# VectorE splits half of x before it waits for h, and the first two units are staged anew

### What is the reference?

```python
h = einsum('bdc,cid->bci', x, W1) + b1            # 512 -> 128 for each channel
h = relu((h - m1) * (g1 * rsqrt(v1 + 1e-5)) + be1)
y = einsum('bci,cdi->bcd', h, W2) + b2            # 128 -> 512 for each channel
y = (y - m2) * (g2 * rsqrt(v2 + 1e-5)) + be2
out = sigmoid(transpose(y, (0, 2, 1)))
```

### Which lines change?

Four things are changed. In each iteration VectorE now splits the first half of x of unit k+3 ahead of the wait for h of unit k+1, and the second half behind the split of h, as before. At the start, one array, packed from the inputs ahead of the launch, brings the parameters of channels 0 and 1, the first-layer weights of channel 0 and x of unit 0 in two transfers of the SyncE queue, where there were four of ScalarE's queue and several of SyncE's. GpSimd does one normalization pass for both first channels, and every pass has fewer steps (the factor -0.5 is multiplied in once). Units 0 and 1 are split in quarters of 512 columns, ScalarE loads its table ahead of the data and makes the high part of channel 0's second-layer weights, and the first layer 2 runs its four high products first, then the four with the low part of h, then the four with the low part of the weights.

```diff
-WARMUPS = 8
-NORM_STEPS = 15
...
+WARMUPS = 7
+FIRST_STEPS = 13
+NORM_STEPS = 14
...
+        lead_raw = sb("lead_raw", [P, LP + HALVES * LEAD_PART])
...
-                        sp.wait_ge(x_split, HALVES * (unit - X_SLOTS))
+                        sp.wait_ge(x_split, HALVES * (unit - X_SLOTS - 1))
...
-            for n in range(2):
-                sp.dma_start(w_raw[:, 0, W0_PARTS[n]], weights[0, :, W0_PARTS[n]])\
-                    .then_inc(w0_loaded[n], DMA)
-            sp.dma_start(par[:, 0:W_SLOTS, :, :], params[:, 0:W_SLOTS, :, :]).then_inc(par_first, DMA)
-            sp.dma_start(x_raw[:, 1, half_cols(0)], x[1, :, half_cols(0)]).then_inc(x1_loaded[0], DMA)
-            sp.dma_start(w_raw[:, 0, W0_PARTS[2]], weights[0, :, W0_PARTS[2]]).then_inc(w0_loaded[2], DMA)
-            sp.dma_start(x_raw[:, 1, half_cols(1)], x[1, :, half_cols(1)]).then_inc(x1_loaded[1], DMA)
+            first = slice(0, LP + LEAD_PART)
+            second = slice(LP + LEAD_PART, LP + HALVES * LEAD_PART)
+            sp.dma_start(lead_raw[:, first], lead[:, first]).then_inc(lead_loaded[0], DMA)
+            sp.dma_start(lead_raw[:, second], lead[:, second]).then_inc(lead_loaded[1], DMA)
+            for n in range(HALVES):
+                sp.dma_start(x_raw[:, 1, half_cols(n)], x[1, :, half_cols(n)]).then_inc(x1_loaded[n], DMA)
+            sp.dma_start(w_raw[:, 0, FW:], weights[0, :, FW:]).then_inc(w0_loaded, DMA)
             load_x(2, 2)
             load_x(3, 3)
             load_weights(1, 1)
+            load_x(4, 0)
             sp.dma_start(par[:, W_SLOTS:, :, :], params[:, W_SLOTS:, :, :]).then_inc(par_rest, DMA)
-            sp.wait_ge(x0_split, J)
-            load_x(4, 0)
-            sp.wait_ge(x_split, HALVES)
+            sp.wait_ge(first_x_split, 2 * J)
             load_x(5, 1)
...
-                b, gamma, beta, mean, var = (par_now[:, slot, n, :] for n in range(KINDS))
-                scale, bias = (norm_now[:, slot, n, :] for n in range(2))
-                v, r, f = veps[:, slot, :], rinv[:, slot, :], fix[:, slot, :]
-                step(pool.tensor_copy(par_now[:, slot:slot + 1, :, :], par[:, bass.ds(channel, 1), :, :]))
+
+                b, gamma, beta, mean, var = (kinds[:, :, n, :] for n in range(KINDS))
+                scale, bias = (norm_now[:, slots, n, :] for n in range(2))
+                v, r, f = veps[:, slots, :], rinv[:, slots, :], fix[:, slots, :]
+                eps, minus_half, three_halves = (consts[:, n, slots, :] for n in range(3))
                 step(pool.tensor_tensor(v, var, eps, ALU.add))
                 step(pool.tensor_tensor(r, v, minus_half, ALU.pow))
+                step(pool.tensor_tensor(v, v, minus_half, ALU.mult))
                 for _ in range(2):
 
                     step(pool.tensor_tensor(f, r, r, ALU.mult))
                     step(pool.tensor_tensor(f, f, v, ALU.mult))
-                    step(pool.tensor_tensor(f, f, minus_half, ALU.mult))
                     step(pool.tensor_tensor(f, f, three_halves, ALU.add))
                     step(pool.tensor_tensor(r, r, f, ALU.mult))
                 if free is not None:
...
-                    set_norm(channel, slot, channel, J * Q * (channel - W_SLOTS + 1))
-
-            eps, minus_half, three_halves = (consts[:, n, :] for n in range(3))
-            for tile, value in ((eps, EPS), (minus_half, -0.5), (three_halves, 1.5)):
-                pool.memset(tile, value).then_inc(consts_set, 1)
+                    at = FIRST_STEPS + NORM_STEPS * (channel - W_SLOTS)
...
-            pool.wait_ge(par_first, DMA)
-            set_norm(0, 0, 0, None)
-            set_norm(1, 1, 1, None)
+            pool.wait_ge(lead_loaded[0], DMA)
+            set_norm(lead_raw[:, 0:LP].rearrange("p (c k n) -> p c k n", c=W_SLOTS, k=KINDS),
+                     slice(0, W_SLOTS), 0, 1, None)
...
+            def split_x(unit, slot, half):
+                cols = half_cols(half)
+                dve.tensor_copy(x_hi[:, slot, cols], x_raw[:, slot, cols]).then_inc(x_hi_done, 1)
+                dve.wait_ge(x_hi_done, HALVES * (unit - 2) + half + 1)
                 dve.tensor_tensor(x_lo[:, slot, cols], x_raw[:, slot, cols],
-                                  x_hi[:, slot, cols].bitcast(F32), ALU.subtract).then_inc(done, 1)
-
-            def split_x(unit, slot, fill, free):
-                dve.wait_ge(x_loaded[slot], DMA * fill)
-                if free is not None:
-                    dve.wait_ge(layer1_done, free)
-                for half in range(HALVES):
-                    cols = half_cols(half)
-                    dve.tensor_copy(x_hi[:, slot, cols], x_raw[:, slot, cols]).then_inc(x_hi_done, 1)
-                    dve.wait_ge(x_hi_done, HALVES * (unit - 2) + half + 2)
-                    x_low(slot, cols, x_split)
+                                  x_hi[:, slot, cols].bitcast(F32), ALU.subtract).then_inc(x_split, 1)
...
                 for k in range(U_BODY):
+                    n = k + SPLIT_LEAD
+                    if not (last and n >= U_BODY):
+                        unit = U_BODY * g + n
+                        dve.wait_ge(x_loaded[n % X_SLOTS], DMA * x_fill(g, n))
+                        if not (first and n < X_SLOTS):
+                            dve.wait_ge(layer1_done, unit - X_SLOTS + 1)
+                        split_x(unit, n % X_SLOTS, 0)
                     if not (last and k + 1 == U_BODY):
                         unit, slot = U_BODY * g + k + 1, (k + 1) % H_SLOTS
                         split_h(unit, slot, None if first and k + 1 < H_SLOTS else J * (unit - H_SLOTS + 1))
-                    n = k + SPLIT_LEAD
                     if not (last and n >= U_BODY):
-                        unit = U_BODY * g + n
-                        split_x(unit, n % X_SLOTS, x_fill(g, n),
-                                None if first and n < X_SLOTS else unit - X_SLOTS + 1)
+                        split_x(U_BODY * g + n, n % X_SLOTS, 1)
...
             for j in range(J):
+                n = j // (J // HALVES)
+                if j % (J // HALVES) == 0:
+                    dve.wait_ge(lead_loaded[n], DMA)
+                    first_weights(n, lead_weights(n), slice(n * LW, (n + 1) * LW))
                 dve.wait_ge(act_x_hi, j + 1)
-                x_low(0, chunk(j), x0_split)
-                if j == 0:
-                    first_weights_lo(1)
-            dve.wait_ge(act_x_hi, J + 1)
-            x_low(1, half_cols(0), x_split)
-            first_weights_hi(2)
-            dve.wait_ge(x1_loaded[1], DMA)
-            dve.tensor_copy(x_hi[:, 1, half_cols(1)], x_raw[:, 1, half_cols(1)]).then_inc(x_hi_done, 1)
-            first_weights_lo(2)
-            dve.wait_ge(x_hi_done, 1)
-            x_low(1, half_cols(1), x_split)
+                first_x_low(0, j, lead_x(j))
...
             split_h(0, 0, None)
-            split_x(2, 2, 1, None)
+            dve.wait_ge(act_w_hi, 1)
+            dve.tensor_tensor(w_lo[:, 0, FW:], w_raw[:, 0, FW:], w_hi[:, 0, FW:].bitcast(F32),
+                              ALU.subtract).then_inc(w0_split, 1)
+            dve.wait_ge(x_loaded[2], DMA)
+            split_x(2, 2, 0)
...
+            def first_layer2():
+
+                pe.wait_ge(act_w_hi, 1)
+                pe.wait_ge(h_done, 1)
+                for j in range(J):
+                    rows = slice(FW + j * P, FW + (j + 1) * P)
+                    pe.matmul(y_psum[:, j, :], w_hi[:, 0, rows], h_hi[:, 0, :], start=True, stop=False)
+                pe.wait_ge(h_split, 1)
+                for j in range(J):
+                    rows = slice(FW + j * P, FW + (j + 1) * P)
+                    pe.matmul(y_psum[:, j, :], w_hi[:, 0, rows], h_lo[:, 0, :], start=False, stop=False)
+                pe.wait_ge(w0_split, HALVES + 1)
+                for j in range(J):
+                    rows = slice(FW + j * P, FW + (j + 1) * P)
+                    pe.matmul(y_psum[:, j, :], w_lo[:, 0, rows], h_hi[:, 0, :], start=False, stop=True)\
+                        .then_inc(layer2_done, 1)
+
...
+                    if first and k == 0:
+                        first_layer1(1)
+                        first_layer2()
+                        continue
...
+            act.wait_ge(warm_set, 1)
+            act.activation(table[:, :], warm[:, 0:1], ACT_FN.Sigmoid)
             for j in range(J):
-                act.dma_start(x_raw[:, 0, chunk(j)], x[0, :, chunk(j)]).then_inc(x0_loaded[j], DMA)
-            for j in range(J):
-                act.wait_ge(x0_loaded[j], DMA)
-                act.copy(x_hi[:, 0, chunk(j)], x_raw[:, 0, chunk(j)]).then_inc(act_x_hi, 1)
+                if j % (J // HALVES) == 0:
+                    act.wait_ge(lead_loaded[j // (J // HALVES)], DMA)
+                act.copy(x_hi[:, 0, chunk(j)], lead_x(j)).then_inc(act_x_hi, 1)
             act.wait_ge(x1_loaded[0], DMA)
-            act.copy(x_hi[:, 1, half_cols(0)], x_raw[:, 1, half_cols(0)]).then_inc(act_x_hi, 1)
-            finish_h(0, 0, 0, None)
```

(188 more changed lines are left out.)

### Where does the old version spend its time?

The page is one execution under the profiler, slowest core; times in us unless marked ns, Lnnn a source line. Parts: engine busy times, 40 slices in busy tenths (PEclk is TensorE's granted clock), DMA queues, the critical chain, the costliest instruction groups (busy, mean ns, idle before and its releaser), DMA issues.

```text
span 1432.4 us, 24941 instructions
## 1 busy us (share of the span) xinstructions
PE 1417.6 (99%) x6155; PEld 1150.4 (80%) x6155; DVE 1224.0 (85%) x1412; ACT 1063.0 (74%) x1544; POOL 617.9 (43%) x1095
## 2 busy tenths in 40 slices
PE   8999999999999999999999999999999999999998
PEld 5888888888888888888888888888888888888887
DVE  7888888888888888888888888888888888888885
ACT  5777777777777777777777777777777777777777
POOL 7635435344354353443534534435344354353430
PEclk9999999999999999999999999999999999999999
DMA  9999999999999999999999999999999999999996
GB/s 348 425 416 401 405 406 399 408 401 400 407 402 404 400 400 410 400 405 402 402 404 405 401 407 399 403 406 397 409 402 401 407 401 406 403 399 409 399 404 253
DMA packets 85115, 571.41 MB, mean 399 GB/s; under 512 B 9584, under 2 KB 10096, under 8 KB 20080
## 3 DMA queue, kind: packets, MB, share of 16 engines
q1 hardware_dynamic: 84528, 570.23, 99.4%
q10 hardware_dynamic: 576, 1.05, 0.3%
HBM read 302.81 MB, written 268.44 MB: 399 GB/s over the span
## 4 chain that ended last, share of the span: by engine, by line
PE 97%; DVE 1%; POOL 1%; ACT 1%; issue 0%; DMA 0%; SPq 0%; ACTq 0%; DVEq 0%; POOLq 0%
PE h_psum L334 17%; PE h_psum L336 16%; PE h_psum L335 16%; PE y_psum L376 16%; PE y_psum L374 16%; PE y_psum L375 16%; DVE x_lo L256 0%; DMA par<-params 0%; ACT y_out L422 0%; DVE x_hi L265 0%; DVE h_lo L273 0%; POOL rinv L200 0%; ACT h_hi L408 0%; ACT h_raw L410 0%; POOL fix L203 0%
## 5 line engine op out<-in xcount | busy, mean ns | idle before, releaser
L422 ACT ACTIVATE y_out<-y_psum,norm_now 128x512 f32<-128x512 f32 x1024 | 712.7, 786 | 0.0
L256 DVE TENSOR_TENSOR x_lo<-x_raw,x_hi 128x1024 fp32r<-128x1024 f32 (+1 forms) x514 | 627.6, 1221 | 19.0 <-ACT x_hi L441 1.2
L408 ACT ACTIVATE h_hi<-h_psum,norm_now 128x512 fp32r<-128x512 f32 x256 | 199.8, 780 | 359.5 <-PE h_psum L336 349.6
L334 PE MATMUL h_psum<-x_hi,w_hi 128*128 128x512 f32 x1020 | 403.9, 396 | 5.4 <-DVE x_lo L256 1.9
L374 PE MATMUL y_psum<-h_hi,w_hi 128*128 128x512 f32 x1024 | 398.3, 389 | 1.7 <-DVE h_lo L273 1.7
L375 PE MATMUL y_psum<-h_lo,w_hi 128*128 128x512 f32 x1024 | 398.2, 389 | 0.0
L376 PE MATMUL y_psum<-h_hi,w_lo 128*128 128x512 f32 x1024 | 398.2, 389 | 0.0
L336 PE MATMUL h_psum<-x_hi,w_lo 128*128 128x512 f32 x1020 | 397.3, 390 | 0.0
L335 PE MATMUL h_psum<-x_lo,w_hi 128*128 128x512 f32 x1020 | 397.2, 389 | 0.0
L265 DVE CAST x_hi<-x_raw 128x1024 fp32r<-128x1024 f32 x508 | 348.8, 687 | 0.0
L210 POOL TENSOR_TENSOR norm_now<-par_now,rinv 128x5 f32<-128x5 f32 x64 | 36.7, 574 | 685.9 <-ACT y_out L422 685.8
(11 more groups left out here) (38 smaller groups left out, 430.6 us busy)
## 6 DMA issues: line engine op xcount, KB each, us to landing
x_raw<-x SPq DMA_DIRECT2D x254, 1024.0 KB, 8.5
out<-y_out SPq DMA_DIRECT2D x254, 1024.0 KB, 7.9
w_raw<-weights SPq DMA_DIRECT2D x63, 512.0 KB, 9.0
out<-y_out SPq DMA_DIRECT2D x7, 256.0 KB, 2.7
x_raw<-x ACTq DMA_DIRECT2D x4, 256.0 KB, 5.6
x_raw<-x SPq DMA_DIRECT2D x2, 512.0 KB, 7.6
par<-params SPq DMA_DIRECT2D x1, 775.0 KB, 13.8
w_raw<-weights SPq DMA_DIRECT2D x1, 256.0 KB, 7.2
```

Source lines behind the costliest of these rows:

```text
L256: dve.tensor_tensor(x_lo[:, slot, cols], x_raw[:, slot, cols], x_hi[:, slot, cols].bitcast(F32), ALU.subtract).then_inc(done, 1)
L334: pe.matmul(acc, wh, xh, start=j == 0, stop=False)
L408: act.activation(h_hi[:, slot, :], h_psum[:, slot, :], ACT_FN.Relu, **norm(0, w_slot)).then_inc(h_done, 1)
L422: act.activation(y_out[:, slot, chunk(j)][:, cols], y_bank(j, n)[:, cols], ACT_FN.Sigmoid, **norm(1 + j, w_slot)).then_inc(y_done, 1)
```

### How fast was the old version?

| what | value |
|---|---|
| time, median of 3 runs | 1435.55 us (1435.5 to 1436.15) |
| profiled execution: its own time, span | 1434.23 us, 1432.4 us |
| TensorE busy | 1417.6 us (99%), granted clock 0.999 |
| VectorE busy | 1224.0 us (85%) |
| ScalarE busy | 1063.0 us (74%) |
| GpSimd busy | 617.9 us (43%) |
| DMA | 571.41 MB, mean 399 GB/s; a 1 MB load of x lands 8.5 us after issue (median) |
| VectorE idle before the split of h, waiting for ScalarE | 173.4 us in 256 units |

### What did the forecast say?

The prediction took TensorE to bound the kernel; 20.8 us from the channel borders plus net 1.7 us from the start made 22.5 us, so 1413.0 us, range 1408.5 to 1420.5 us.

### What happened to the run time?

Faster: a run takes 1.6% less time than it did.

| | before | after |
|---|---|---|
| time, median of 4 runs | 1435.67 us (1435.5 to 1436.15) | 1412.01 us (1411.8 to 1413.21) |
| span of the profiled execution | 1432.4 us | 1410.2 us |
| VectorE busy | 1224.0 us | 1223.8 us |
| VectorE idle before the split of h | 173.4 us | 153.0 us |
| layer 1 of unit 2 begins | 21.33 us | 20.50 us |

The ratio is 0.9836, with a 95% interval of 0.9819 to 0.9853: about 24 us less. The span fell by 22.2 us, since the profiled execution of the kernel before (1434.23 us) was 1.4 us faster than its median. The last three rows part these 22.2 us: 0.83 us from the start, 21.37 us from all that follows.

The account below looks back on a forecast made before the run.

Parts of the forecast that it names:

- TensorE bounds the kernel, 0.33 us are lost at each border, 63 x 0.33 = 20.8 us.: At each of 63 channel borders, two TensorE matmul steps take 0.78 us instead of 0.45; removing this gives 20.8 us.
- The change fills VectorE's idle time of about 1 us ahead of the split of h.: In VectorE's loop, half of x fills the 1.02 us wait for h; weights split one to two us earlier.
- the term built on it: At the channel borders, earlier weights save 0.33 us at each of 63 borders, 20.8 us in all.
- The low part of h comes later, but TensorE wants it only after another layer 1.: In the loop, h's low part comes up to 1.9 us later, but TensorE first runs another layer 1, 2.7 us.
- The start gives 3 us and loses 1.3 of it to VectorE, net 1.7 us.: At the start, one shorter norm pass brings layer 2 some 3 us forward; 1.3 us is given back, net 1.7.
- the 3 us: At the start, one shorter norm pass, begun with the first transfer, brings layer 2 some 3 us forward (estimate).
- the 1.3 us: At the start, about 1.3 us is given back because VectorE is behind with x of units 2 and 3.
- VectorE's backlog: At the start, VectorE is behind with x of units 2 and 3, giving back about 1.3 us.
- The strongest way to the other side: x lands late, now that VectorE waits for x before h.: In the loop, late x costs 0.1 us in each of 256 units, about 1439 us; slower had chance 0.04.

### Why was the prediction right, and where a step was wrong?

The prediction was 1413.0 us (1408.5 to 1420.5), faster; measured were 1412.01 us against 1435.67. The cause of the gain is the border of channels. Before the change, the low part of each new channel's weights was ready only when TensorE already wanted it, because VectorE split all of x of a unit between the split of h and the weights. TensorE then lost time at 61 of the 63 borders, 21.4 us in all. With half of x ahead of the wait for h, the weights are ready 1.88 us before they are wanted, and no border costs anything.

1. *TensorE bounds the kernel, 0.33 us are lost at each border, 63 x 0.33 = 20.8 us.* Right in the place, and close in size. From layer 1 of unit 2 to the last matmul the changed kernel took 21.37 us less (1384.42 against 1405.79). Before, 61 borders show the two long steps, not 63. Above 0.227 us a step they add up to 19.8 us: 0.66 us at the first border, about 0.32 us at each other. Some 1.6 us more lie in the few steps behind them, which took 0.228 to 0.233 us. So it is partly luck that 63 x 0.33 us comes so near. With the new order of VectorE alone, put into the kernel before, that stretch shrank by 21.40 us and the kernel took 1414.38 us; with the new order alone taken out of the changed kernel, steps of 0.44 and 0.34 us came back and it took 1432.28 us.
2. *The change fills VectorE's idle time of about 1 us ahead of the split of h.* Wrong, though the term built on it came out. In the iteration that splits the weights VectorE still waits 1.02 us for h in the changed kernel. Over the run, its idle time there fell from 173.4 to 153.0 us, and that is about what the span lost: its work is the same (1224.0 and 1223.8 us busy). Moving the weights ahead of x, in the kernel before, leaves the idle time in place and gives the same gain (1413.19 us). What counts is how much of VectorE's work lies between h and the weights: 3.7 us of x before (two halves, 711.81 to 715.54), 1.9 us after, none in that experiment; the weights were then ready 0.01, 1.88 and 3.74 us before TensorE was free for them. Little seems to be enough: at the two borders that showed no gap before the change, the weights were ready 0.19 us ahead.
3. *The low part of h comes later, but TensorE wants it only after another layer 1.* Right that it costs nothing: no matmul of layer 2 starts late behind 24 us. But it hardly came later at all. In three of four units VectorE begins it 0.13 us after ScalarE has written h (median), and in the unit behind the weights 0.89 us after, both as before the change.
4. *The start gives 3 us and loses 1.3 of it to VectorE, net 1.7 us.* Wrong in its reason, and its size is not settled; no row gave the 3 us or the 1.3 us. In the profiled executions layer 2 of unit 0 began 2.42 us earlier, but layer 1 of unit 2 only 0.83 us; the medians of runs give the new start and the shorter norm passes 2.4 to 2.9 us (below). TensorE had waited 2.69 us for ScalarE's copy of the second-layer weights, which stands behind both reads of h, and the clock behind that pause was granted at 0.56, so twelve matmuls took 4.44 us instead of 2.85. VectorE's backlog, the reason forecast, was the next limit in line: with the copy put ahead of the reads of h, the clock stayed at 1.00 and layer 1 of unit 2 began another 1.98 us earlier, but waits for VectorE took back 1.5 us of that, and the kernel took 1411.75 us, which the runs do not tell from 1412.01.
5. *The strongest way to the other side: x lands late, now that VectorE waits for x before h.* It did not happen. The median load of x landed 10.1 us after issue instead of 8.5, and still no wait for it shows. VectorE's costliest groups after (line, engine, operation, out<-in, count | busy us, mean ns | idle before, with what ended it):

```profile
L278 DVE TENSOR_TENSOR x_lo<-x_raw,x_hi 128x1024 fp32r<-128x1024 f32 x508 | 622.5, 1225 | 17.6
L276 DVE CAST x_hi<-x_raw 128x1024 fp32r<-128x1024 f32 x508 | 348.8, 687 | 0.0
L285 DVE TENSOR_TENSOR h_lo<-h_raw,h_hi 128x512 fp32r<-128x512 f32 x256 | 176.9, 691 | 153.0 <-ACT h_raw L449 153.0
```

The casts of x, which begin each split, show no idle time before them (the 17.6 us ahead of the subtractions are 35 ns each behind their own cast); only h is waited for. The two steps of a split take 687 ns (cast) and 1225 ns (subtraction) for the same 1024 columns. The Trainium skill, "VectorE: DVE Perf Modes", section "The perf-mode tier table", puts a float32 copy in its 2x mode and a float32 operation on two tensors in 1x; the trace agrees in kind, with a factor of 1.78 between the two.

What the new start and the shorter norm passes are worth in the measured time is known less well than the rest. By medians it is 2.4 us with the new order in place (1414.38 us without them, 1412.01 with) and 2.9 us without it (1432.28 us against 1435.22, the median of 13 executions of the kernel before; 2 to 5 us by the interval). In the profiled execution without the new order the last matmul began 1.84 us earlier than before, 1.11 us of it from the start and 0.65 us at the first border, which had no gap there. Behind the start, the shorter passes gave nothing once the new order was in: the stretch from layer 1 of unit 2 to the last matmul took 1384.39 us with the old passes and 1384.42 us with the shorter ones.

### What carries over to other kernels?

Where the bounding engine loses a little at a regular place, look at what the feeding engine does in its queue just ahead of the operand that is wanted there, and move what is not yet due behind it or ahead of its last wait; the feeding engine need not get any less idle for that. A regular gap can be read from start to start even where the table of idle time does not show it: here some 21 us at 61 borders, of which the view of waits of the kernel before named one, of 0.4 us (who waited <- for whom: us in total, times, longest):

```profile
PE h_psum L334 <- DVE w_lo L241: 0.4, 1, 0.4
```

And a start that is pulled forward on one engine pays only as far as the next engine follows.

### What did the runs show of the hardware?

TensorE's clock fell after short pauses. With the new order alone, TensorE waited 1.97 us for its first layer 2 and the granted clock behind it was 0.55; in the kernel before and with the weights split first it waited 1.69 us and the clock stayed at 1.00. Each is a single execution. Stretches and timeline of the kernel with the new order alone:

```profile
16.80:18.60 1.80, 0.00 (x0) 0.00 (x0) 0.67 (x2) 1.80 (x4) 1.64 (x3) 1.00 1.00 416
18.60:22.40 3.80, 3.72 (x9) 2.94 (x10) 3.73 (x6) 3.48 (x4) 3.49 (x5) 0.55 1.04 434
```

```profile
20.30 0.63 PE L378 MATMUL y_psum<-h_lo,w_hi 128*128 128x512 f32 x1
20.72 0.63 PE L379 MATMUL y_psum<-h_hi,w_lo 128*128 128x512 f32 x1
...
22.43 0.39 PE L377 MATMUL y_psum<-h_hi,w_hi 128*128 128x512 f32 x1
22.66 0.39 PE L378 MATMUL y_psum<-h_lo,w_hi 128*128 128x512 f32 x1
```

At the low level (1.2 GHz) the matmuls start 0.42 to 0.43 us apart, at the high one (2.4 GHz) 0.23 us. The Trainium skill, "TensorE: Matmul & The Clock Gate", section "Wait — 56ns, not 53.3ns?", states 426.7 ns for 512 columns at the low level, and the trace agrees. The kernel with the new order alone began layer 1 of unit 2 1.78 us later than before, though the change had not touched its start, and 1.58 us of this lies in the twelve matmuls of the first layer 2 (4.43 us instead of 2.85). So a difference of 1 to 2 us at the start of this kernel can be mostly the clock's.
